# A new order for the steps of all engines in a two-layer decoder kernel

**Profile.** One profiled execution on the slowest core, in us unless ns is written; L12 is line 12 of the kernel. 1 busy time (PEld: TensorE's weight loads), 2 busy tenths in 40 slices (PEclk: granted clock), 3 DMA queues, 4 the chain that ended last, 5 costly groups with the idle time before them and its releaser, 6 DMA issues.

```text
span 669.6 us, 15181 instructions
## 1 busy us (share of the span) xinstructions
PE 574.9 (86%) x4774; PEld 424.8 (63%) x4774; DVE 430.2 (64%) x1183; ACT 314.4 (47%) x743; POOL 255.8 (38%) x399
## 2 busy tenths in 40 slices
...
DMA packets 90477, 77.22 MB, mean 115 GB/s; under 512 B 11528, under 2 KB 83616, under 8 KB 87488
## 3 DMA queue, kind: packets, MB, share of 16 engines
...
## 4 chain that ended last, share of the span: by engine, by line
PE 53%; DVE 18%; issue 9%; DMA 7%; POOL 5%; ACT 5%; SPq 2%; DVEq 1%; POOLq 0%; ACTq 0%
PE ps L1832 6%; PE ps L2154 4%; PE ps L2046 4%; PE ps L2033 4%; PE ps L2309 3%; PE ps L2266 3%; PE ps L2291 3%; PE ps L2165 3%; DMA f<-k_scr 2%; PE ps L2262 2%; PE ps L1828 2%; ACT wa L1164 2%; PE ps L2286 2%; PE ps L2106 2%; DMA stack<-x_scr 2%
## 5 line engine op out<-in xcount | busy, mean ns | idle before, releaser
L1627 DVE TENSOR_REDUCE negm<-ps 128x4 f32<-128x512 f32 x128 | 84.4, 688 | 35.0 <-PE ps L2266 29.7
L1164 ACT ACTIVATE wa<-ps 128x1024 f32<-128x1024 f32 x64 | 65.5, 1024 | 60.7 <-PE ps L2291 50.9
L2154 PE MATMUL ps<-nT,f 128*128 128x128 f32 x368 | 50.1, 286 | 1.7 <-DVE wb L1615 0.9
L2154 PEld LDWEIGHTS ps<-nT,f 128*128 128x128 f32 x368 | 46.8, 202 | 2.5 <-DVE wb L1615 1.2
L2309 PE MATMUL ps<-wa,f 128*32 128x128 f32 x1024 | 42.4, 291 | 4.1 <-POOL f L789 2.7
L1094 ACT ACTIVATE wa<-ps,row_sums 128x128 f32<-128x128 f32 x120 | 33.8, 375 | 24.0 <-PE ps L2033 23.9
L825 POOL DMA_INDIRECT x_scr<-y_tok,selT x32 | 31.9, 998 | 25.8 <-ACT stack L1145 11.1
L2046 PE MATMUL ps<-w_w,wa 128*128 x240 | 34.1, 288 | 2.6 <-ACT wa L1094 1.6
L1904 PE MATMUL ps<-identb 128*128 128x512 bf16 x72 | 29.5, 430 | 7.6 <-issue 2.7
L2266 PEld LDWEIGHTS ps<-stack 75*128 75x128 bf16 x352 | 27.6, 98 | 11.9 <-issue 1.5
L2266 PE MATMUL ps<-stack 75*128 75x128 bf16 x352 | 34.6, 221 | 0.0
...
## 6 DMA issues: line engine op xcount, KB each, us to landing
...
```

What stands on the lines that cost most here:

```text
L1164: link.release(act.activation(wa[:, u % 2, :], BF[u % 2], ACT.Exp, scale=SCALE), hWA.filled, hWA.at(stage, n * 4 + u), hB.freed)
L1627: v.tensor_reduce(negm[:, g4 * 4:g4 * 4 + 4, j], A[u % 2].rearrange("p (h k) -> p h k", h=4), AX.X, ALU.max, negate=True).then_inc(hA.free ...
L2154: last = mm(A[x % 2][:, c * S:(c + 1) * S], gu_of[x % NGU][:, c * S:(c + 1) * S], nT[:, k % 2, q * S:(q + 1) * S], start=True, stop=True)
```

**Timings so far.**

- time, median of 3: 668.35 us (662.79 to 671.21)
- span of the profiled execution: 669.6 us
- TensorE busy: 574.9 us (86%)
- VectorE busy: 430.2 us (64%)
- ScalarE busy: 314.4 us (47%)
- GpSimd busy: 255.8 us (38%)
- chain that ended last: PE 53%, DVE 18%, issue 9%, DMA 7%, POOL 5%, ACT 5%

**Computes.**

```
x = x + L0_attn(layernorm(x))      # gated recurrence and a gated feed-forward
x = x + L0_xattn(layernorm(x), ctx_1024, ctx_1024)    # rotary cross attention, 16 heads of 8
x = x + L0_ffn(layernorm(x))       # first mixture: shared expert + top 2 of 8 routed experts
x = x + L1_attn(layernorm(x))      # attention of the rows with the largest |q| only
x = x + L1_xattn(ctx_1024, ctx_1024, layernorm(x))    # cross attention
x = x + L1_ffn(layernorm(x))       # second mixture: argmax expert of 8, capped
```

```
shared = (silu(x @ shared_gate.T) * (x @ shared_up.T)) @ shared_down.T
probs = sigmoid(x @ router_w.T + routing_bias)
scores, indices = top_k(probs, 2)            # normalised to sum 1, put into w
combined = einsum('tei,eih,te->th', silu(g) * u, down_w, w)
```

**Change tried.** All tables of all engines have a new order. The loops over the first 23 tiles become steps of `LATE` (`tk`, `tg`, `td`, `tn`, `ts`, `to`, `tc`, `tp` from number 0), apart from the first weight copies `tc.0` to `tc.2`, which stand in `WOVEN`. The scatter of the first mixture becomes one step for each batch (`sc`), and the building of GpSimd's constant masks becomes three steps (`ow`): two early in `WOVEN`, the third in `LATE`. A loop of the sync engine over attention stacks is unrolled. `scatter` itself is as it was.

```diff
-                with sp.Fori(0, NSTEP // 3) as i:
-                    for p in range(3):
-                        load_stack(a, i * 3 + (p + 2), (p + 2) % 3)
-                        store_m(a, i * 3 + (p + 1), (p + 1) % 3)
+                for n in range(2, NSTEP):
+                    load_stack(a, n, n % 3)
+                    store_m(a, n - 1, (n - 1) % 3)
...
-            def first_rows(part):
+            def owns(part):
+
+                chain.settle()
+                if part == 0:
+                    g.wait_ge(w_loaded[3], W_LOADS[3])
+                    link(g.tensor_scalar(negthr[:, :], thr[:, :], -1.0, None, ALU.mult))
+                    g.memset(own_q, 0.0)
+                    link(g.memset(own_o, 1.0))
+                own_qh = own_q.rearrange("p (h u) -> p h u", h=H)
+                for d in range(part * DH // 2, (part + 1) * DH // 2) if part < 2 else []:
+                    link(g.affine_select(out=own_qh, in_=own_qh, compare_op=ALU.not_equal, fill=SCALE, base=-H * d,
+                                         pattern=[[-1, H], [0, NTOP]], channel_multiplier=1))
+                for c in range(NC) if part == 2 else []:
...
+                g.sem_inc(owns_ready, 1)
+
+            def token_rows(b):
 
                 g.wait_ge(zero0_stored, 32)
-                g.wait_ge(dve_front, after("ps.0"))
-                for b in range(part * HB // 2, (part + 1) * HB // 2):
-                    scatter(b, 0)
+                g.wait_ge(dve_front, after("ps.%d" % (b // HB)))
+                scatter(b, b // HB)
...
             attention(0)
-            g.wait_ge(w_loaded[3], W_LOADS[3])
-            link(g.tensor_scalar(negthr[:, :], thr[:, :], -1.0, None, ALU.mult))
...
-            g.sem_inc(owns_ready, 1)
-
-            g.wait_ge(dve_front, after("ps.1"))
-            for b in range(HB, B):
-                scatter(b, 1)
-
             attention(2)
...
             attention(0)
-
-            pe.wait_ge(act_front, after("nt.3"))
-            slots_in(0)
-            for x in range(NT0):
-                gate_up(x)
-                k, q = group_of(x)
-                if q == 0:
-                    slots_in(k + 1)
-                if x >= 2:
-                    expert_down(x - 2)
             attention(2)
...
 WOVEN = {
     "PE": """
...
-            ro.1 V0.6 V1.6 M0.7 B3.6 o1.5 V2.6 X0.6 po.2 V3.6 o0.6 B0.7 B1.7 bk.2 X1.6 V0.7 B2.7 V1.7 B3.7
-            o1.6 sg.0 X0.7 V2.7 V3.7 cu.0 su.0 o0.7 tr.2 sg.1 X1.7 ro.2 o1.7 po.3 su.1 bk.3 so.0 so.1 sg.2
-            su.2 tr.3 ro.3 so.2 sg.3 su.3 cu.1 so.3
...
+            bk.2 V2.6 o0.6 B0.7 B1.7 V3.6 B2.7 X1.6 V0.7 B3.7 V1.7 o1.6 X0.7 su.0 cu.0 sg.0 tr.2 V2.7 V3.7 ro.2
+            X1.7 o0.7 o1.7 sg.1 po.3 bk.3 su.1 so.0 sg.2 so.1 tr.3 su.2 sg.3 ro.3 su.3 cu.1 so.2 so.3
...
     "DVE": """
...
-            x4.7 x5.7 x6.7 x7.7 P0.7 lg.1 E0.7 N0.6 ta.0 tb.0 N1.6 ad.2 sa.2 sb.2 N0.7 nr.2 cc.0 ps.0 te.0
-            N1.7 hd.0 gc.0 lg.2 hd.1 ad.3 sa.3 sb.3 sd.0 sd.1 nr.3 hd.2 lg.3 sd.2 ta.1 tb.1 hd.3 cc.1 ps.1
-            te.1 sd.3 wt.0
...
+            P0.7 E0.7 N0.6 ad.2 ta.0 sa.2 sb.2 N1.6 tb.0 N0.7 nr.2 cc.0 ps.0 N1.7 hd.0 te.0 ad.3 sa.3 sb.3 hd.1
+            lg.2 nr.3 sd.0 sd.1 hd.2 lg.3 tc.0 tc.1 ta.1 tb.1 wt.0 hd.3 cc.1 ps.1 sd.2 sd.3 tc.2 te.1
...
     "POOL": """
-            c0.0 c1.0 c0.1 c1.1 c0.2 c1.2 c0.3 c1.3 c0.4 rs.0 c1.4 c0.5 c1.5 rs.1 c0.6 c1.6 c0.7 c1.7 rs.2
-            fa.0 rs.3 fb.0
+            c0.0 c1.0 c0.1 c1.1 ow.0 ow.1 c0.2 c1.2 c0.3 c1.3 c0.4 c1.4 rs.0 c0.5 c1.5 rs.1 c0.6 c1.6 c0.7 rs.2
+            c1.7 sc.0 sc.1 sc.2 rs.3 sc.3 sc.4 sc.5 sc.6 sc.7 sc.8 sc.9 sc.10 sc.11 sc.12 sc.13 sc.14 sc.15
...
 LATE = {
     "PE": """
-            td.21 td.22 tg.23 tg.24 tk.7 td.23 tg.25 td.24 tg.26 td.25 tg.27 td.26 tk.8 tg.28 td.27 tg.29 td.28
...
+            tk.0 tg.0 tg.1 tg.2 tk.1 td.0 tg.3 tg.4 td.1 tg.5 tg.6 td.2 td.3 tk.2 td.4 td.5 tg.7 tk.3 tg.8 tg.9
+            td.6 td.7 tg.10 tg.11 tk.4 td.8 td.9 td.10 td.11 tg.12 tg.13 tg.14 td.12 td.13 td.14 tg.15 tg.16
+            td.15 tk.5 td.16 tg.17 tg.18 tg.19 tg.20 tg.21 tk.6 td.17 td.18 td.19 td.20 tg.22 tg.23 td.21 td.22
```

More of the change, by code:

```diff
@@ L371, in place @@
             return 2 + n if kind == "cnt" else n // 2
-        ORDER = {eng: FRONT[eng] + [s for s in WOVEN[eng] if not of_attention(s) and s[:2] not in ("fa", "fb")]
+        ORDER = {eng: FRONT[eng] + [s for s in WOVEN[eng] if not of_attention(s) and s[:3] not in ("sc.", "ow.", "tc.")]
                  + [s for s in LATE[eng] if s[:-2] in SIGNALS[eng]]
@@ L795, in attention @@
                             copies(int(s[3]), int(s[1]))
-                        elif s in ("fa.0", "fb.0"):
-                            first_rows("ab".index(s[1]))
+                        elif s[:3] == "sc.":
+                            token_rows(int(s[3:]))
+                        elif s[:3] == "ow.":
+                            owns(int(s[3:]))
                         else:
@@ L817, in attention @@
                             scatter_out(int(n))
+                        elif kind == "sc":
+                            token_rows(int(n))
+                        elif kind == "ow":
+                            owns(int(n))
                         else:
@@ L1153, in group_nT @@
                     act.wait_ge(gu_done, lo2 + n2)
+                else:
+                    act.wait_ge(pe_front, after("su.1", "ro.1"))
                 act.activation(nT[:, k % 2, 0:n * S], T[:, 0:n * S], ACT.Copy).then_inc(slots_nT, 1)
@@ L1782, in mixture_step @@
                                          ALU.mult))
-                elif kind == "gc":
-                    for x in range(NGU - 1):
-                        gu_copy(x)
                 elif kind == "hd":
@@ L1797, in _ @@
             attention(0)
-            for x in range(NT0):
-                gu_copy(x + NGU - 1)
-                expert_product(x)
             attention(2)
@@ L2136, in slots_in @@
                     pe.wait_ge(slots_nT, k)
+                else:
+                    pe.wait_ge(act_front, after("nt.3"))
                 for j in range(n):
@@ L2389 @@
-            wo3.2 qs.0 fa2.3 fbk.2 fc2.3 wo0.3 fa3.3 qtr.1 fc3.3 wo1.3 q.1 wo2.3 qs.1 v2.1 wo3.3 v2.2 qtr.2
-            fbk.3 v2.3 v0.1 q.2 v0.2 qs.2 v0.3 qtr.3 q.3 qs.3
+            ctr.0 k2.0 k.0 ks.0 str.0 ctr.1 v2.0 str.1 k.1 z.0 z.1 ctr.2 ctr.3 ya.0 dt.0 dt.1 ya.1 k2.1 str.2
+            dt.2 wy.0 str.3 ks.1 sbk.0 z.2 ya.2 dt.3 v0.0 ftr.0 fa0.0 z.3 fa1.0 wy.1 wy.2 k2.2 fa2.0 fc0.0 sbk.1
+            ya.3 wy.3 fc1.0 sbk.2 ks.2 fc3.0 sbk.3 wo0.0 ftr.1 fa3.0 k.2 k2.3 wo1.0 fc2.0 wo2.0 wo3.0 fa0.1
@@ L2391 @@
+            fa1.1 fc1.1 fc0.1 fa3.1 fc2.1 ftr.2 fa0.2 wo0.1 fbk.0 wo1.1 fa2.1 ftr.3 fc3.1 fc1.2 wo2.1 wo3.1
+            fc0.2 fa1.2 ks.3 fbk.1 fa3.2 k.3 wo0.2 fa2.2 qtr.0 fc2.2 wo1.2 wo2.2 fa0.3 fa2.3 fc0.3 fc3.2 fa1.3
+            qtr.1 q.0 wo3.2 fc1.3 fa3.3 qs.0 v2.1 v2.2 fbk.2 v2.3 wo0.3 wo1.3 fc3.3 v0.1 fc2.3 wo2.3 wo3.3 q.1
+            fbk.3 v0.2 qs.1 v0.3 qtr.2 qtr.3 qs.2 q.2 q.3 qs.3
        """.split(),
     "ACT": """
-            cnT.0 snT.0 k2c.0 gz.0 gdt.0 gya.0 cnT.1 v2c.0 xhat.0 snT.1 gz.1 cnT.2 k2c.1 cnT.3 xhat.1 sq.0 snT.2
@@ L2394 @@
[L2394 to L2397, removed]
+            cnT.0 k2c.0 snT.0 cnT.1 snT.1 v2c.0 cnT.2 cnT.3 gz.0 gdt.0 gya.0 gdt.1 gz.1 gya.1 snT.2 xhat.0 snT.3
+            k2c.1 xhat.1 sq.0 gz.2 gdt.2 gya.2 fnT.0 gdt.3 silu0.0 silu1.0 gz.3 k2c.2 xhat.2 gya.3 sq.1 silu2.0
@@ L2398 @@
+            sq.2 xhat.3 fnT.1 silu3.0 silu0.1 k2c.3 fo.0 sq.3 fnT.2 silu1.1 silu2.1 silu0.2 silu3.1 fo.1 silu1.2
+            silu3.2 silu2.2 fnT.3 silu0.3 silu2.3 qnT.0 fo.2 silu1.3 silu3.3 v2c.1 v2c.2 v2c.3 fo.3 qnT.1 qnT.2
+            qnT.3
        """.split(),
     "DVE": """
-            st.0 st.1 snorm.0 st.2 st.3 krope0.0 krope1.0 snorm.1 prod.0 yap.0 scan.0 ksplit.0 sout.0 snorm.2
-            sadd.0 krope0.1 masks.0 snorm.3 v0c.0 fnorm.0 prod.1 yap.1 scan.1 krope1.1 yap.2 prod.2 sout.1 scan.2
@@ L2402 @@
[L2402 to L2406, removed]
+            st.0 st.1 snorm.0 snorm.1 krope1.0 st.2 st.3 krope0.0 ksplit.0 krope0.1 prod.0 yap.0 scan.0 snorm.2
@@ new lines @@
+            snorm.3 yap.1 sout.0 prod.1 scan.1 sadd.0 fnorm.0 yap.2 krope1.1 prod.2 ksplit.1 scan.2 v0c.0 sout.1
+            sout.2 prod.3 scan.3 sadd.1 fprod0.0 fprod1.0 sadd.2 yap.3 sout.3 krope1.2 fnorm.1 fnorm.2 sadd.3
+            fprod2.0 fprod3.0 krope0.2 ksplit.2 fprod0.1 fprod1.1 masks.0 fprod2.1 fadd.0 fnorm.3 st2.0 fprod3.1
+            fprod0.2 fprod1.2 qnorm.0 krope1.3 fadd.1 krope0.3 fprod2.2 st2.1 ksplit.3 fprod0.3 qnorm.1 fprod3.2
+            qrope0.0 qrope1.0 fprod1.3 qsplit.0 v0c.1 fprod2.3 fprod3.3 fadd.2 st2.2 fadd.3 st2.3 qnorm.2
@@ L2432 @@
-            su.2 tr.3 ro.3 so.2 sg.3 su.3 cu.1 so.3
+            A0.0 A1.0 A2.0 A3.0 A4.0 A5.0 A6.0 A7.0 A0.1 M0.0 A1.1 A2.1 A3.1 A4.1 A5.1 A6.1 A7.1 B0.0 B1.0 B2.0
+            M0.1 V0.0 V1.0 B3.0 A0.2 X0.0 V2.0 V3.0 A1.2 A2.2 o0.0 B0.1 B1.1 A3.2 A4.2 X1.0 V0.1 A5.2 A6.2 V1.1
```

(94 more changed lines are left out.)

122 lines of the change are left out of this document (33 added, 89 removed).

**After the run.** Slower: a run takes 12.4% more time than it did.

The changed kernel takes 749.4 us (median of 4; 743.63 to 752.28) against 666.21 us for the kernel before beside it: ratio 1.124, 95% interval 1.117 to 1.131. That is 83.2 us more, with the same matmuls.

The account below looks back on a forecast made before the run. The prediction held that no single engine bounds the whole span, TensorE being busy 574.9 of 670 us. Gains of 1 + 2 + 6 = 9 us from 668.35 gave about 659.5 us, range 648 to 669 us.

Parts of the forecast that it names:

- that a new order can only take back idle time: Whole kernel: reordering removes no instruction, matmuls between stalls keep their length, so only TensorE's 95 idle us can be won.
- A sixteenth of the idle time, 6 us: Rest of the kernel: the other orders take back a sixteenth of TensorE's 95 idle us, about 6 us, without listed waits.
- The scatters' wait of 1.07 us goes, 1 to 2 us gained: First mixture, first half's scatters: GpSimd's 1.07 us variance-step wait for VectorE should go, about 1 us, at most 2.
- The 7.4 us pause before the second half's rows gets 2 us shorter: First mixture, TensorE from 297.57 to 304.99 us: about two more gate-and-up steps of 0.89 us ahead, about 2 us less.
- Moving the masks gives nothing, the pacing stays: First mixture, GpSimd: moving ownership masks gains nothing alone; the 3.87 us wait for the first expert output behind them stays.
- The way to the other side: First mixture: gate-and-up runs on two PSUM banks, 46 tiles waiting some 0.3 us each, add 14 us; time near 674 us.

**Why the prediction was wrong.**

It forecast 659.5 us, 9 us faster; the kernel became 12.4% slower, far outside the range of 648 to 669 us.

**Main cause.** The new order itself, in nearly every stage. With the changed kernel's code and all tables in the old order the time is 663.58 us against 663.78 for the kernel before. With one stage in the old order it fell from 749.4 us by 32.6 (recurrence), 26.2 (second mixture), 16.7 (first cross attention) and 6.5 (tiles of the first mixture, not clear of noise). An engine does its steps in the order of its table; a step that has to wait holds all ready steps behind it, and if another engine waits for one of those, the wait travels. In the second mixture about half of the 26.2 us was traced to two kinds of steps on one engine: with VectorE's weight copies and output evictions alone back in their old sequence, which also takes evictions out from behind a rank step of 3.6 us, TensorE's waits for evictions fell from 20.0 to 4.6 us and the time by 13.0 us.

**The step that failed first: that a new order can only take back idle time.** The prediction took 95 idle us of TensorE as what there was to win, and put the matmuls at a fixed length. Idle time went from 94.7 to 152.3 us, and the same 4774 matmuls took 594.0 us in place of 574.9. An order that fits worse adds waits without any limit that the idle time of before would set.

**"A sixteenth of the idle time, 6 us".** This term, two thirds of the sum, rested on no wait; it had the wrong sign. The stages of which the prediction read no wait lost most: the recurrence, whose four tables all changed, became 30.0 us longer and the second mixture 21.2 us. One delay in the recurrence shows how an order does it. TensorE and VectorE of the changed kernel, in order of time:

```profile
124.40 0.60 PE L1816 MATMUL ps<-ident,oT 128*128 128x128 f32 x4
```

```profile
129.48 0.69 DVE L1345 TENSOR_TENSOR v0x<-ps,bv 128x512 f32<-128x512 f32 x1 [1.72 <-PE ps L1825]
130.42 1.41 DVE L1323 SCALAR_TENSOR_TENSOR f<-ps,w_cols,xn_tm 128x512 f32<-128x512 f32 x2 [0.25 <-PE ps L1820]
131.75 0.68 DVE L1328 TENSOR_TENSOR x_tok<-x_tok,ps 128x512 f32<-128x512 f32 x1
...
136.14 0.69 DVE L1328 TENSOR_TENSOR x_tok<-x_tok,ps 128x512 f32<-128x512 f32 x1 [1.97 <-PE ps L1816]
...
138.82 1.12 DVE L1277 TENSOR_SCALAR w_w<-x_tok,mv,rstd 128x128 f32<-128x128 f32 x4
```

The third block's output lay turned in PSUM at 125.0 us. Its residual sum started at 131.75, behind a value eviction that waited 1.72 us for TensorE (L1345) and two products of the fourth block (L1323). Its normalisation (L1277), which leads to the query projection, came at 138.82, because the fourth block's sum and statistics (136.14) stand between. This delay is a small part of the loss. The same turn of the third block in the kernel before:

```profile
98.04 0.60 PE L1828 MATMUL ps<-ident,oT 128*128 128x128 f32 x4
```

When the third block lay turned, the changed kernel was already 124.40 - 98.04 = 26.4 us behind; from there to the end of the stage it lost the last 3.6 of the 30 us. That every part of the recurrence's loss is of this kind is argued; that its order costs 30 us is shown. Which of its moves cost most was not tried, and where the first 26.4 us went stays open.

**"The scatters' wait of 1.07 us goes, 1 to 2 us gained".** It grew. GpSimd of the changed kernel; L865 is the variance step, L830 a scatter:

```profile
286.09 0.20 POOL L865 TENSOR_TENSOR ps_a<-mv,eps_tile 128x4 f32<-128x4 f32 x1 [3.08 <-DVEq L1787]
...
288.45 1.10 POOL L830 DMA_INDIRECT x_scr<-y_tok,selT  x1 [0.95 <-DVEq L1787]
...
300.04 0.96 POOL L830 DMA_INDIRECT x_scr<-y_tok,selT  x1 [0.30 <-issue]
318.59 0.96 POOL L830 DMA_INDIRECT x_scr<-y_tok,selT  x1 [17.59 <-ACT stack L1147]
```

Six scatters in place of eight stand ahead of the variance step now, so GpSimd reached it sooner and waited 3.08 us where it had waited 1.07. From the first scatter of the first half of the tokens to the end of its last it took 301.0 - 275.3 = 25.7 us, against 262.3 - 238.4 = 23.9 before. The prediction counted that the work that the step waits for comes earlier, and not that the change also moves two scatters from ahead of the step to behind it.

**"The 7.4 us pause before the second half's rows gets 2 us shorter".** The reading was wrong: the 7.4 us, from 297.57 to 304.99, are a detour of the chain over GpSimd and a transfer, in which TensorE did 48 matmuls (5.35 us busy). It stood idle 2.07 us there. First the transposes in the kernel before (L2138), then the same place in the changed kernel, where the transposes (L2128) start without idle time:

```profile
304.99 0.66 PE L2138 MATMUL ps<-ident,stack 128*128 128x128 f32 x4 [2.07 <-DMA stack<-x_scr]
```

```profile
346.38 3.25 PE L2144 MATMUL ps<-nT,f 128*128 128x128 f32 x24 [0.57 <-DVE wb L1610]
349.46 0.60 PE L2128 MATMUL ps<-ident,stack 128*128 128x128 f32 x4
```

So the whole idle time went, and the forecast of 2 us fits it by luck, as it was taken from a pause that was not there. It did not pay, since waits elsewhere in that stage took more: 8.1 us of down steps for ScalarE's evictions, 4.4 us of gate and up for VectorE.

**"Moving the masks gives nothing, the pacing stays".** This held: GpSimd stands idle 17.59 us for the first expert output, 3.87 before.

**The way to the other side.** Named were runs of gate-and-up steps round two PSUM banks, 14 us. The stage did get 14.1 us longer, but that the two figures agree is luck: with the tiles alone in the old order 5.1 us of it came back, and its longest total wait was that of the down steps. As a price of the whole it was a sixth of the loss. The Trainium skill, page "Perfetto Trace Analysis", section "Matmuls", advises to rotate independent matmul groups through different PSUM banks so that eviction and matmuls overlap. The trace agrees: in runs of up to five down steps on two banks 14 waits for the eviction add up to 8.1 us, and with the down steps mostly alternating with gate and up 3 waits to 1.4 us.
